# A four-layer graph network on eight cores: all weight splits on VectorE, new orders of work, and the first graph pair's weight product in two parts

### What is the reference?

```python
h = relu(layernorm(x))                                     # layer 0: attention, three hops
e = leaky_relu(sj[:, None, :] + si[:, :, None] + ab, 0.2)  # sj, si: two scores of each node of h
alpha = adj * exp(e)
t = alpha / (alpha.sum(-1, keepdims=True) + 1e-12)
x = x + relu(h @ Wk[0] + (t @ h) @ Wk[1] + (t @ (t @ h)) @ Wk[2] + bk.sum(0))

h = relu(layernorm(x))                                     # layer 1: mean of the neighbours
x = x + relu(h @ W_self + (adj @ h / max(deg, 1e-6)) @ W_agg)

h = relu(layernorm(x))                                     # layer 2: GCN
x = x + relu(dh * ((adj + I) @ (dh * h)) @ kernel + bias)  # dh = rsqrt(deg + 1)

h = relu(layernorm(x)); s = (h @ w) @ a                    # layer 3: attention
A = exp(leaky_relu(8 * tanh((s_i + s_j) / 8), 0.1)) * adj
x = x + (A / A.sum(-1) * deg) @ h @ w
```

### Which lines change?

Five things are changed.

- The remainders of all seven weight blocks are subtracted on VectorE; the GpSimd step for it has no place in the order any more.
- Every engine's order is another one, and so are the order of the loads (the attention weights and the last weight block later, the last two pairs of x last) and the PSUM banks of nearly all steps.
- In pair 0 the product with W1|W0 runs in two parts: `w10` takes features 0 to 127, and a new step `w10c`, three places later, takes features 128 to 255 and adds the bias. Only `w10c` waits for the second weight block and for the bias.
- The warm-ups grow from 21 to 29: 7 and not 4 ahead of the score constant, 12 and not 8 ahead of the first transposes, 4 and not 3 ahead of the score weights. A warm-up is one fp32 matmul, which the profile records as two passes.
- The warm-ups write another bank.

```diff
-DVE_SPLITS = 3
+DVE_SPLITS = 7
...
 SP_ORDER = {
     "ldsm": [0],
-    "ldx": [(1, 2), 3, 9, 11, 20, 22, 24, 27],
-    "ldw": [4, 7, 8, 16, 17, 18, 19],
+    "ldx": [(1, 2), 3, 9, 10, 14, 16, 27, 28],
+    "ldw": [4, 6, 7, 17, 18, 19, 26],
     "ldwv": [5],
-    "ldbk": [6],
-    "ldgb": [10],
-    "ldwa": [12],
-    "lda": [13, 14, 15, 21, 23, 25, 26, 28],
+    "ldbk": [8],
+    "lda": [11, 12, 15, 21, 22, 23, 24, 25],
+    "ldgb": [13],
+    "ldwa": [20],
...
 PE_ORDER = {
     "sconst": [0],
-    "turn0": [(1, 2), 4, 12, 13, 28, 29, 60, 63],
+    "turn0": [(1, 2), 4, 12, 15, 28, 30, 63, 64],
     "score": [3],
-    "w2": [5, 6, 17, 18, 33, 39, 64, 70],
-    "s0row": [7, 9, 21, 22, 40, 48, 66, 73],
-    "w10": [8, 10, 23, 25, 50, 62, 80, 85],
+    "w2": [5, 6, 18, 19, 36, 40, 68, 69],
+    "w10": [7, 11, 24, 25, 50, 58, 79, 84],
+    "s0row": [8, 9, 20, 23, 39, 48, 72, 73],
+    "w10c": [10],
...
 DVE_ORDER = {
...
-    "wlo_d": [14, 19, 20],
+    "wlo_d": [13, 18, 19, 70, 71, 94, 171],
...
 POOL_ORDER = {
...
-    "am": [9, 18, 24, 25, 26, 70, 76, 77],
-    "self": [10, 16, 48, 50, 57, 80, 85, 86],
+    "am": [7, 8, 23, 26, 45, 64, 65, 77],
...
-    "wlo": [17, 21, 39, 71],
...
-WARM_UPS = {('sconst', 0): 4, ('turn0', 0): 8, ('turn0', 1): 4, ('score', 0): 3, ('turn0', 2): 2}
-WARM_BANK = 4
+WARM_UPS = {('sconst', 0): 7, ('turn0', 0): 12, ('turn0', 1): 4, ('score', 0): 4, ('turn0', 2): 2}
+WARM_BANK = 7
...
+            def w10_part(p, lo, hi, chunk):
+                for b in range(lo, hi):
+                    for i, (left, right) in enumerate(((h0t_hi, wts_hi), (h0t_hi, wts_lo), (h0t_lo, wts_hi))):
+                        pe.matmul(of_graph("w10", p, b, 0, 2 * feat), left[:, p % RING, chunk, b, :], right[:, W10 + chunk, :],
+                                  start=(chunk == 0 and i == 0), stop=False, skip_group_check=True)
+                    if chunk == chunks - 1:
+                        last = pe.matmul(of_graph("w10", p, b, feat, 2 * feat), ones_r[:, :], bias_l0[:, :], start=False,
+                                         stop=False, skip_group_check=True)
+                if chunk == chunks - 1:
+                    last.then_inc(done["hw10_ps"], hi - lo)
+
             def w10(p, lo, hi):
 
                 bank_free("w10", p, lo, hi, ("x1", G * p + hi))
-                if p == 0 and lo == 0:
+                wait(pe, "h0t_lo", G * p + hi)
+                if p == 0:
+                    wait(pe, f"wts_lo{W10}", 1)
+                    w10_part(p, lo, hi, 0)
+                    return
+                if p == 1:
                     wait(pe, f"wts_lo{W10}", 1)
                     wait(pe, f"wts_lo{W10 + 1}", 1)
-                    pe.wait_ge(done["ones_r"], 1)
+                    wait(pe, "ones_r", 1)
                     wait(pe, "bias_l0", 1)
-                wait(pe, "h0t_lo", G * p + hi)
...
+            def w10c(p, lo, hi):
+
+                wait(pe, f"wts_lo{W10 + 1}", 1)
+                wait(pe, "ones_r", 1)
+                wait(pe, "bias_l0", 1)
+                w10_part(p, lo, hi, 1)
```

More of the change, by code:

```diff
@@ L42 @@
     "sconst": [0],
-    "turn0": [(1, 2), 4, 12, 13, 28, 29, 60, 63],
+    "turn0": [(1, 2), 4, 12, 15, 28, 30, 63, 64],
     "score": [3],
[3 rows of a table removed]
[L48 to L53, removed]
[3 rows of a table removed]
-    "wgcn": [68, 71, 77, 78, 96, 111, 116, 117],
-    "s4row": [81, 90, 102, 114, 115, 121, 123, (126, 127)],
@@ L59 @@
-    "agg4": [93, 101, 106, 118, 119, 124, 128, (130, 131)],
-    "watt": [109, 110, 120, 122, 125, 129, 132, (133, 134)],
[4 rows of a table added]
+    "trT": [13, 14, 26, 29, 47, 55, 82, 83],
+    "tin": [16, 17, 31, 32, 52, 60, 85, 86],
+    "tout": [21, 22, 33, 34, 54, 71, 89, 91],
+    "amT": [27, 35, 43, 49, 75, 87, 92, 100],
[4 rows of a table added]
+    "wgcn": [65, 66, 80, 81, 96, 112, 116, 117],
+    "late": [70],
+    "s4row": [90, 94, 104, 108, 114, 122, 124, (128, 129)],
+    "agg4": [99, 102, 110, 118, 121, 125, 127, (131, 132)],
@@ L61 @@
+    "watt": [111, 119, 120, 123, 126, 130, 133, (134, 135)],
 }
 ACT_ORDER = {
-    "h0": [(0, 1), 5, 19, 20, 34, 39, 72, 77],
-    "whi": [2, 9, 10, 29, 36, 52, 85],
-    "h0hi": [(3, 4), 8, 22, 24, 42, 43, 78, 81],
+    "h0": [(0, 1), 5, 19, 20, 35, 36, 65, 74],
+    "h0hi": [(2, 3), 7, 23, 24, 41, 42, 81, 82],
+    "whi": [4, 8, 9, 32, 38, 54, 89],
     "uhi": [6],
-    "bhi": [7],
[4 rows of a table removed]
-    "trt": [21, 23, 40, 41, 64, 76, 101, 102],
-    "inner": [25, 26, 44, 45, 73, 84, 108, 111],
-    "amt": [37, 54, 60, 65, 87, 109, 121, 132],
@@ L76 @@
[L76 to L79, removed]
[4 rows of a table removed]
-    "lth": [106, 115, 127, 143, 144, 151, 155, (162, 163)],
-    "e4": [107, 117, 130, 145, 146, 152, 156, (164, 165)],
-    "a4hi": [125, 126, 136, 147, 153, 159, 166, (167, 168)],
+    "s0c": [10, 12, 25, 29, 49, 60, 86, 87],
+    "hw2": [11, 14, 26, 37, 53, 71, 84, 88],
+    "bhi": [13],
+    "z0": [15, 16, 30, 31, 52, 62, 90, 91],
@@ new lines @@
+    "e0": [17, 18, 33, 34, 55, 63, 92, 95],
+    "trt": [21, 22, 39, 40, 66, 72, 100, 101],
+    "inner": [27, 28, 43, 44, 68, 78, 106, 107],
+    "amt": [45, 48, 59, 69, 97, 109, 123, 124],
+    "h2": [46, 47, 58, 61, 80, 105, 117, 119],
+    "h2hi": [50, 51, 64, 67, 83, 108, 120, 121],
+    "hwagg": [56, 57, 70, 73, 96, 118, 131, 132],
+    "h3": [75, 76, 85, 94, 104, 133, 138, 139],
+    "a3hi": [77, 79, 98, 99, 113, 134, 140, 142],
+    "later": [93],
+    "h4": [102, 103, 122, 126, 136, 147, 151, (157, 158)],
@@ L87 @@
+    "th": [110, 111, 128, 135, 141, 150, 154, (160, 161)],
+    "lth": [112, 114, 129, 137, 143, 152, 155, (162, 163)],
+    "e4": [115, 116, 130, 145, 146, 153, 156, (164, 165)],
+    "a4hi": [125, 127, 144, 148, 149, 159, 166, (167, 168)],
     "outl": [169],
@@ L90 @@
 DVE_ORDER = {
[5 rows of a table removed]
-    "wlo_d": [14, 19, 20],
[L97 to L104, removed]
[12 rows of a table removed]
-    "gpre": [133, 150, 153, 155, 195, 230, 236, 241],
[10 rows of a table removed]
[5 rows of a table added]
+    "wlo_d": [13, 18, 19, 70, 71, 94, 171],
+    "consts": [15],
+    "ulo": [16],
+    "blo": [21],
@@ L128 @@
+    "deg": [25, 34, 45, 54, 56, 65, 67, 129],
+    "degmax": [28, 36, 53, 66, 101, 114, 117, 138],
+    "att": [29, 31, 57, 61, 89, 107, 148, 149],
+    "rrow": [33, 35, 62, 63, 95, 110, 153, 154],
+    "rdeg": [42, 44, 55, 84, 102, 139, 140, 141],
[12 rows of a table added]
+    "gpre": [135, 142, 168, 169, 195, 233, 240, 242],
[10 rows of a table added]
 }
 POOL_ORDER = {
-    "rstd0": [(0, 1), 2, 3, 4, 7, 8, 23, 54],
-    "trans": [5, 6, 11, 12, 27, 53, 68, 72],
-    "am": [9, 18, 24, 25, 26, 70, 76, 77],
-    "self": [10, 16, 48, 50, 57, 80, 85, 86],
@@ L135 @@
-    "rstd2": [13, 14, 33, 34, 56, 73, 84, 87],
-    "deg1": [15, 19, 29, 30, 31, 32, 36, 60],
-    "wlo": [17, 21, 39, 71],
[L138 to L142, removed]
[3 rows of a table removed]
+    "rstd0": [(0, 1), 2, 3, 4, 11, 12, 30, 35],
+    "trans": [5, 6, 15, 16, 31, 34, 61, 62],
[3 rows of a table added]
+    "self": [19, 21, 37, 47, 52, 60, 68, 91],
[3 rows of a table added]
@@ L146 @@
+    "resc": [36, 46, 50, 56, 57, 58, 90, 98],
+    "gscale": [38, 49, 53, 59, 73, 86, 94, 96],
[3 rows of a table added]
 }
 BANK = {
-    "score": [6],
+    "score": [1],
     "sconst": [0],
-    "late": [1],
[3 rows of a table removed]
-    "trT": [0, 7, 0, 7, 7, 4, 4, 1],
-    "w10": [(2, 3), (4, 5), (1, 2), (3, 4), (0, 1), (4, 5), (6, 7), (2, 3)],
-    "amT": [0, 4, 4, 2, 3, 0, 7, 7],
[3 rows of a table removed]
[L161 to L164, removed]
-}
@@ L167 @@
-WARM_UPS = {('sconst', 0): 4, ('turn0', 0): 8, ('turn0', 1): 4, ('score', 0): 3, ('turn0', 2): 2}
-WARM_BANK = 4
+    "late": [6],
[3 rows of a table added]
+    "trT": [3, 6, 6, 6, 2, 7, 4, 5],
+    "w10": [(0, 1), (4, 5), (0, 1), (4, 5), (0, 1), (2, 3), (6, 7), (2, 3)],
+    "amT": [7, 7, 2, 7, 6, 1, 0, 3],
[3 rows of a table added]
+    "wgcn": [5, 6, 0, 1, 1, 3, 3, 4],
+    "s4row": [5, 2, 6, 7, 7, 1, 4, (6, 7)],
+    "agg4": [1, 7, 2, 5, 4, 5, 4, (5, 2)],
+    "watt": [(4, 5), (2, 3), (6, 7), (0, 1), (2, 3), (6, 7), (0, 1), (5, 4)],
+}
+WARM_UPS = {('sconst', 0): 7, ('turn0', 0): 12, ('turn0', 1): 4, ('score', 0): 4, ('turn0', 2): 2}
@@ L965, in _ @@
             steps = {"score": score, "sconst": sconst, "late": late, "turn0": turn0, "turn2": turn2, "s0row": s0row,
-                     "trT": trT, "amT": amT, "s4row": s4row, "w2": w2, "w10": w10, "tin": tin, "tout": tout,
+                     "trT": trT, "amT": amT, "s4row": s4row, "w2": w2, "w10": w10, "w10c": w10c, "tin": tin, "tout": tout,
                      "wL1": wL1, "agg2": agg2, "agg3": agg3, "agg4": agg4, "wgcn": wgcn, "watt": watt}
```

### What does the profiler show before the change?

The page is one execution under the profiler, slowest core; times in us unless marked ns, Lnnn a source line. Parts: engine busy times, 40 slices in busy tenths (PEclk is TensorE's granted clock), DMA queues, the critical chain, the costliest instruction groups (busy, mean ns, idle before and its releaser), DMA issues. The chain is left out here.

```text
span 158.4 us, 3268 instructions; the slowest of 8 cores (157.1 to 158.4 us)
## 1 busy us (share of the span) xinstructions
PE 147.6 (93%) x908; PEld 131.4 (83%) x908; DVE 113.9 (72%) x429; ACT 93.7 (59%) x216; POOL 66.9 (42%) x131
## 2 busy tenths in 40 slices
PE   7999999999999999999999996999699999949992
PEld 7989889888898888878999985878588998939891
DVE  0347556685994286167576998779789999999793
ACT  3157576496786472476787303956755758367820
POOL 3210060055794864931922506854504271624230
PEclk9999999999999999999999999999999999996998
DMA  4899994000000000000000000000000012002115
GB/s 63 178 271 228 307 240 146 2 0 0 4 2 2 0 0 4 0 0 0 4 2 0 2 0 0 0 4 0 2 0 6 0 66 68 4 0 68 66 66 199
DMA packets 6253, 7.94 MB, mean 50 GB/s; under 512 B 726, under 2 KB 4188, under 8 KB 6236
## 3 DMA queue, kind: packets, MB, share of 16 engines
q1 hardware_dynamic: 6092, 7.62, 17.6%
q10 hardware_dynamic: 144, 0.13, 0.2%
HBM read 5.65 MB, written 2.10 MB: 49 GB/s over the span
## 5 line engine op out<-in xcount | busy, mean ns | idle before, releaser
L391 POOL TENSOR_TENSOR rstd<-var_eps,minus_half 128x2 f32<-128x2 f32 (+1 forms) x34 | 23.2, 684 | 57.2 <-DVE var_eps L640 55.9
L469 ACT ACTIVATE h_of<-xs,shift,rstd 128x256 f32<-128x256 f32 x48 | 26.1, 596 | 13.7 <-DVE shift L645 13.3
L629 DVE BATCH_NORM_STATS2 stats<-xs 128x6 f32<-128x256 f32 x64 | 23.3, 411 | 7.3 <-DMA xs<-in_x 7.3
L810 PE MATMUL banks<-wts_hi,agg_hi 128*128 128x256 f32 x64 | 19.1, 299 | 0.3 <-DVE agg_lo L700 0.3
L810 PE MATMUL banks<-wts_hi,agg_lo 128*128 128x256 f32 x64 | 18.2, 285 | 0.0
L810 PE MATMUL banks<-wts_lo,agg_hi 128*128 128x256 f32 x64 | 18.2, 284 | 0.0
L645 DVE SCALAR_TENSOR_TENSOR shift<-moments,rstd 128x2 f32<-128x2 f32 (+1 forms) x26 | 8.6, 333 | 9.1 <-POOL rstd L391 9.0
L810 PE MATMUL banks<-wts_hi,h0t_hi 128*128 128x512 f32 x32 | 13.4, 418 | 0.0
L810 PE MATMUL banks<-wts_hi,h2t_hi 128*128 128x512 f32 x32 | 13.0, 407 | 0.0
L810 PEld LDWEIGHTS banks<-wts_hi,agg_hi 128*128 128x128 f32 x64 | 12.3, 192 | 0.8 <-issue 0.5
L558 ACT CAST agg_hi<-banks 128x512 fp32r<-128x512 f32 (+1 forms) x17 | 9.3, 557 | 6.3 <-issue 3.7
(11 more groups left out here) (106 smaller groups left out, 400.0 us busy)
## 6 DMA issues: line engine op xcount, KB each, us to landing
xs<-in_x SPq DMA_DIRECT2D x7, 256.0 KB, 7.1
wts<-in_w SPq DMA_DIRECT2D x7, 256.0 KB, 8.0
out<-xs SPq DMA_DIRECT2D x7, 256.0 KB, 2.1
adj_sb<-in_adj SPq DMA_DIRECT2D x8, 128.0 KB, 7.1
xs<-in_x SPq DMA_DIRECT2D x2, 128.0 KB, 3.0
wv_t_sb<-in_wv_t SPq DMA_DIRECT2D x1, 256.0 KB, 7.1
w_att_t_sb<-in_w_att_t SPq DMA_DIRECT2D x1, 256.0 KB, 7.2
gcn_bias_row<-in_b_gcn SPq DMA_DIRECT2D x1, 128.0 KB, 6.8
```

The costliest lines, as they stand in the source:

```text
L391: pool.tensor_tensor(rstd[:, s, p, lo:hi], var_eps[:, s, p, lo:hi], minus_half[:, 0:hi - lo], ALU.pow)\
L469: last = act.activation(h_of[s][:, p % RING, b, :], xs[:, p, b, :], ACT.Relu, bias=shift[:, s, p, b:b + 1], scale=scale[:, p, b:b + 1])
L629: last = dve.bn_stats(stats[:, s, p, b, :], xs[:, p, b, :])
L810: last = pe.matmul(dst, left[:, c, b, :], right(c), start=(first and c == 0 and i == 0), stop=(closes and c == chunks - 1 and i == 2), ski ...
```

### How long did it take before?

| what | value |
|---|---|
| time, median of 3 runs | 160.22 us (159.92 to 164.36) |
| the profiled execution's own time | 160.19 us |
| its span on the slowest core | 158.4 us (cores: 157.1 to 158.4) |
| TensorE busy | 147.6 us (93%) |
| VectorE busy | 113.9 us (72%) |
| ScalarE busy | 93.7 us (59%) |
| GpSimd busy | 66.9 us (42%) |
| VectorE busy in 80 to 100, 100 to 120, 120 to 140 us | 17.59, 16.19, 19.22 us of 20 |
| TensorE busy in the same stretches | 18.55, 18.14, 19.80 us of 20 |
| TensorE's granted clock in 140 to 158 us | 0.89 of full speed |

### What happened to the run time?

Faster: a run takes 2.7% less time than it did.

The kernel after takes 156.16 us (median of 4 runs, 155.96 to 156.28); the kernel before, run beside it, 160.09 us. The ratio is 0.973, 95% interval 0.969 to 0.977: faster by 2.7%. Some executions on eight cores run slower because the cores of one die lag; they are in the medians but not in the ratios.

What follows compares the result with a forecast made beforehand. The prediction took TensorE to bound the kernel, busy for 147.6 of 158.4 us. It summed 160.2 + 1.0 (start) - 3.0 (waits and lower clock) = 158.2 us, range 155.0 to 161.5.

Steps and rivals of the forecast that it cites:

- The waits: TensorE's three waits behind VectorE's or GpSimd's late work, 2.1 + 1.7 + 1.4 = 5.2 us; 3.0 us off, lower clock included.
- the lower clock: Clock of 0.89 in the last 18 us, following a wait of 1.9 us, said to cost over 1 us more.
- VectorE's load: VectorE gains four subtractions of 0.68 us, 2.7 us in all, in stretches where it isn't full.
- GpSimd relieved of the subtractions: GpSimd loses four subtractions of 1.3 us, so its `trans` and `rstd` come sooner.
- The warm-ups: At the start, eight more warm-ups are 16 passes, 3.6 us, about 0.6 us filling idle time; expected loss 1.0 us.
- an earlier fast rate: At the start, fewer gaps bring TensorE's fast passes sooner, so the loss is 1.0 us and not 3.0 us.
- W1|W0 in two parts: The two parts of the W1|W0 product remove no wait, since TensorE had none there.

### Why was the prediction wrong in size?

The forecast was 158.2 us (155.0 to 161.5), with 0.33 for faster by over 2%. The kernel takes 156.16 us against 160.09, ratio 0.973: the time is inside the range and the direction was right, but the gain of 3.9 us is about twice the 2.0 us forecast (2.7% by the ratio, against 1.2%).

**Main cause of the measured outcome.** In the kernel before, VectorE instructions that read two tensors from SBUF were held until a wide GpSimd instruction that had begun earlier ended, and the new orders avoid most of these hold-ups. Before, they stretched VectorE's work by about 9.0 us in 20 instructions; after, by 3.3 us in 8. VectorE feeds TensorE late in the kernel (16 to 19 us busy of each 20 from 80 us on), so TensorE waited there. It is shown by a kernel with the old orders, all splits on VectorE, and GpSimd's wide instructions replaced by narrow ones of about the same duration (the products themselves left out): it took 155.7 us against 160.3 us with them, with GpSimd as busy as before. With the hold-ups taken out of both, the old orders (155.7 us) are not slower than the new ones (156.0 us, with eight warm-ups more). So most of what the new orders bring is that they avoid the hold-ups; the 3.3 us of them that are left cost next to nothing.

**The waits: mechanism in part, size wrong.** The prediction took 3.0 us off for half of TensorE's three waits of 5.2 us and the lower clock together. This is the term that was mis-sized: with the warm-ups of before, the new orders took 155.09 us (ratio 0.959), 5.0 us under the kernel before's 160.09 and 6.0 us under the 161.13 us that it took beside them. Of the three waits 0.5 us was left. Two new ones came late, 2.6 us, and the granted clock stayed at 1.00 where it had been 0.89 in the last 18 us. The prediction put the clock at over 1 us; one core of the kernel before that kept 1.00 was 0.9 to 1.0 us shorter than two that started alike, so that part was nearly right. The step behind the size that failed was VectorE's load: the prediction had it gain 2.7 us by the four subtractions and put its hold-ups at nothing. It lost 4.5 us (113.9 to 109.4 us busy). The trace of before had the sign of it: `shift` on 128x2 elements took 349 ns in the mean, more than twice what the same form takes undisturbed (154 ns).

**GpSimd relieved of the subtractions: no gain.** The prediction let GpSimd's `trans` and `rstd` come sooner by it. With the four subtractions put on VectorE alone, under the old orders, the kernel took 160.33 us (ratio 0.999); with them put back on GpSimd under the new orders, 156.34 us. Their place doesn't matter: on VectorE alone they removed 1.9 us of hold-ups and added 2.7 us of work.

**The warm-ups: the size right, in part by luck.** A loss of 1.0 us was forecast, as the balance of more passes and an earlier fast rate. Putting the 21 warm-ups back gave 1.1 us (156.16 to 155.09), and 29 in the kernel before cost 1.0% (0.5 to 1.5). On the slowest core the first weight product went from 13.12 to 14.24 us, but that start varies by 1.6 us over the cores of one execution before and by 2.5 us after, so the single number 1.0 owes something to chance. With the 21 put back it was 13.75 us on the slowest core.

**W1|W0 in two parts: as forecast, by the traces only.** It was said to remove no wait. TensorE had no wait at that product before and has none after. The split was not tried alone.

**What stays open.** Which of the new orders, of which engine, avoids the hold-ups isn't known: one engine's old order beside the others' new ones wasn't tried. The banks weren't tried alone either. The loads were: with their old order the kernel took 156.23 us. Without GpSimd's wide work the new orders were run with 29 warm-ups only; if the eight added ones cost 1.1 us there too, about 0.8 us would be the orders' own (an estimate: 156.03 - 1.1 against 155.70). That is no more than the lower clock is worth, and the clock was 1.00 on the slowest core there against 0.985 under the old orders.

### What carries over to other kernels?

When VectorE is nearly full where the end is set, compare the mean of its small instructions with two SBUF operands to their undisturbed duration: `shift` at 349 ns against 154 ns said that VectorE was being held by GpSimd. Count VectorE's work by undisturbed durations, and put GpSimd's wide instructions where VectorE reads PSUM or waits: of its instructions that read PSUM, 4 in the kernel before and 9 in the kernel after began with 0.2 us or more of a wide one left, and none was held. Moving single instructions from one engine to the other gave nothing here. Warm-ups that fill TensorE back to back delay the first product like any work: add them only where TensorE would be idle.

### What did the runs show of the hardware?

**How long a GpSimd instruction takes does not decide whether it holds VectorE.** A GpSimd power on 128x2 elements takes 0.70 to 0.74 us, longer than many wide products, and holds nobody: with 39 of them in place of wide work `shift` took 154 ns. A wide product of 0.66 us, put in 25 places, brought `shift` to 315 ns. The two differ both in width and in function, so which of these decides isn't shown.

**What is held.** Of the instructions that started in the kernel before with 0.2 us or more of a wide GpSimd instruction left, all 13 `shift` (two SBUF operands) were held, as were two of three `var_eps`, which read one; none of the four that read PSUM was, and none of the five `stats`, which read one tensor of 128x256.

**A late GpSimd is dear.** 25 narrow instructions of 0.74 us, put behind each rstd, cost 6.3 us. The change removed 5.7 us of hold-ups (9.0 to 3.3) and gained 3.9 us.

**The warm-ups' rate changes at another moment on each core.** The same 24 passes ahead of the first transposes in the kernel after, on core 7:

```profile
5.48 5.00 PE L770 MATMUL banks<-ones 128*128 128x128 f32 x24
...
10.32 0.38 PE L817 MATMUL banks<-ident,h_of 128*128 128x128 f32 x2
```

and on core 1:

```profile
5.34 2.94 PE L770 MATMUL banks<-ones 128*128 128x128 f32 x24
8.13 0.38 PE L817 MATMUL banks<-ident,h_of 128*128 128x128 f32 x2
```

That is 0.21 us a pass in the mean against 0.12 us; the first 14 passes on core 7, at 1.04 us, took 0.24 us each. The first weight product of the eight cores starts between 11.75 and 14.24 us after the change, and between 11.53 and 13.12 us before it. The time is that of the slowest core, so the late ones count: cores 4, 6 and 7 started it at 13.78, 14.04 and 14.24 us and had spans of 153.7 to 154.2 us, while cores 1, 2, 3 and 5 started at 12.1 us or earlier and had 151.7 to 151.9 us. The granted clock reads 1.00 on all of them in this stretch, so this change of rate shows only in the durations of the passes.

The Trainium skill says in TensorE: Matmul & The Clock Gate, "What's actually happening", that the array starts at 1.2 GHz and goes to 2.4 GHz once it has been at work, at a moment that depends on the phase of a monitor that doesn't start with the kernel. The two rates of the passes, 0.24 and 0.12 us, and the differences between cores fit that.
